# Nested attention with paired scores, streamed value products and rows prepared three batches ahead

## What was changed

The scores of both groups of a batch are issued one behind the other, from two row halves and to two banks, once both groups of the batch before have been exponentiated. In the value products the values (16 columns, a column of ones, zeros up to 32) are the stationary operand and the transposed exponentials are streamed; four heads go to four quarters of the output's partitions. The row sums come out of the ones column, so the exponentials no longer accumulate. ScalarE copies the 256 columns of a batch out, TensorE transposes them back, and VectorE inverts the sums and scales all eight heads at once. Rows are transposed three batches ahead, queries and keys stay two ahead, the masked keys go from one ahead to two. The order of the work on all four engines changes with it. Semaphores that moved between the stages are not shown, nor is the buffer of the sums, which is gone.

```diff
@@ -240,6 +238,8 @@
         mpick = sb("mpick", [128, 128])
         VA = [Eflat[:, 2048 + 512 * i:2560 + 512 * i].rearrange("p (h c) -> p h c", h=NH) for i in range(2)]
         OTr = Eflat[:, 3072:3584]
+        VN = [Eflat[:, 4608 + 256 * i:4864 + 256 * i].rearrange("p (h c) -> p h c", h=8) for i in range(2)]
+        OTn = Eflat[:, 5120:5376]
         bias1 = unit(4, [NH, 128])
         mneg = unit(5, [B, 128])
         mrow = unit(6, [B, 128])
...
@@ -249,7 +249,7 @@
         st62 = sb("st62", [128, 2, 6])
         rstd2 = sb("rstd2", [128, 2])
 
-        q2, k2, V2, h1 = ([valM[:, 2 * i + j, :] for j in range(2)] for i in range(4))
+        q2, k2, h1 = ([valM[:, 2 * i + j, :] for j in range(2)] for i in (0, 1, 3))
         O2, OT2, tmpx, tmpy = (valM[:, 8 + i, :] for i in range(4))
         qR, kR = ([rowM[:, 4 * i + 2 * j:4 * i + 2 * j + 2, :] for j in range(2)] for i in range(2))
         gob = valM[:, 12, :]
...
@@ -368,17 +368,19 @@
             std(3, 1, *std1)
             std(3, 1, *std2)
             keys(0, 0)
+            norm_bias(2, 0)
+            keys(1, 1)
 
             def body(b, par, known, it):
-                one, two, three, four = (known is None or known + n <= LAST for n in (1, 2, 3, 4))
-                if one:
-                    keys(b + 1, 1 - par)
+                two, three, four = (known is None or known + n <= LAST for n in (2, 3, 4))
+                if two:
+                    keys(b + 2, par)
                 if three:
                     residual(b + 3, 1 - par)
                 if four:
                     std(b + 4, par, *std1)
-                if two:
-                    norm_bias(b + 2, par)
+                if three:
+                    norm_bias(b + 3, 1 - par)
                 if four:
                     std(b + 4, par, *std2)
             over_batches(pool, body, 2)
...
@@ -401,6 +403,11 @@
                 act.wait_ge(st.s_T, u + 1)
                 wait(act, st.s_Of, u - 1)
                 nc.scalar.copy(PT[g % 2][:].rearrange("p j q -> p (j q)"), bP2[g % 2][:, :]).then_inc(st.s_Te, 1)
+
+            def evict_oc(n):
+                act.wait_ge(st.s_Of, n * 2 + 2)
+                wait(act, st.s_tb, n)
+                nc.scalar.copy(OTn, bO[:, 0:256]).then_inc(st.s_Oc, 1)
 
             def gated(n, par):
 
...
@@ -427,24 +434,25 @@
                     at = st.at(g, par)
                     act.wait_ge(st.s_mx, u + 1)
                     wait(act, st.s_T, u - 3)
-                    wait(act, st.s_rs, u - 3)
                     for j in range(4):
                         last = nc.scalar.activation(P4[at][:, j, :], bS[g % 2][:, 128 * j:128 * j + 128], ACT.Exp,
-                                                    bias=nmx[:, g % 2, j:j + 1], accum_out=sums[:, st.at(g, par), j:j + 1])
+                                                    bias=nmx[:, g % 2, j:j + 1])
                     last.then_inc(st.s_exp, 1)
-                    if not (known == 0 and g == 0):
-                        evict_t(b, g - 1)
-                    if g == 0 and (known is None or known + 3 <= LAST):
-                        gated(b + 3, 1 - par)
-                    if g == 1 and (known is None or known + 2 <= LAST):
-                        evict_qk(b + 2, par)
+                if known != 0:
+                    evict_oc(b - 1)
+                evict_t(b, 0)
+                if known is None or known + 2 <= LAST:
+                    evict_qk(b + 2, par)
+                if known is None or known + 3 <= LAST:
+                    gated(b + 3, 1 - par)
+                evict_t(b, 1)
 
             def run(follow):
                 evict_qk(1, 1)
                 over_batches(act, body, 2)
                 if follow is not None:
                     follow(7)
-                evict_t(B, -1)
+                evict_oc(LAST)
             return start, run
 
         def nest_dve(dve, link, follow):
...
@@ -458,6 +466,9 @@
                 link(V_.tensor_scalar(nwT[:], wideT[:], nwb[:, 0:1], None, ALU.mult))
                 link(V_.tensor_scalar(nbT[:], wideT[:], nwb[:, 1:2], None, ALU.mult))
                 link(V_.tensor_scalar(gwide, wide[:], gates[:, 1:2], None, ALU.mult))
+                for i in range(2):
+                    V_.memset(VN[i][:, :, st.dh + 1:32], 0.0)
+                    V_.memset(VN[i][:, :, st.dh], 1.0)
                 V_.tensor_tensor(gob, gwide, st.bo[:], ALU.mult).then_inc(st.s_cst, 1)
 
             def stats(n, par, src, six, out2, s_st, s_mv):
...
@@ -494,20 +505,20 @@
 
             def evict_v(par, job):
                 dve.wait_ge(st.s_V, job + 1)
-                V_.tensor_tensor(V2[par], bV[:, 0:128], st.bv[:], ALU.add).then_inc(st.s_Ve, 1)
-
-            def evict_o(b, g, par):
-                while g < 0:
-                    g += NS
-                    b = b - 1
-                    par = 1 - par
-                at = st.at(g, par)
-                dve.wait_ge(st.s_Of, b * NS + (g + 1))
-                dve.wait_ge(st.s_rs, b * NS + (g + 1))
-                w = 4 * st.dh
-                V_.tensor_tensor(O2[:, w * g:w * g + w].rearrange("p (j d) -> p j d", j=4),
-                                 bO[:, 0:w].rearrange("p (j d) -> p j d", j=4),
-                                 rs[:, at, :].unsqueeze(2).to_broadcast([128, 4, st.dh]), ALU.mult).then_inc(st.s_Oe, 1)
+                V_.tensor_tensor(VN[par][:, :, 0:st.dh], bV[:, 0:128].rearrange("p (h d) -> p h d", h=8),
+                                 st.bv[:].rearrange("p (h d) -> p h d", h=8), ALU.add).then_inc(st.s_Ve, 1)
+
+            def evict_o(n):
+                OA = bY1[:, 0:256].rearrange("p (h c) -> p h c", h=8)
+                inv = rs[:, 0:2, :].rearrange("p g j -> p (g j)")
+                reach = wide[:].rearrange("p (h d) -> p h d", d=st.dh)[:, :, 0]
+                dve.wait_ge(st.s_tb, n + 1)
+                V_.reciprocal(inv, OA[:, :, st.dh]).then_inc(st.s_rsr, 1)
+                dve.wait_ge(st.s_rsr, n + 1)
+                V_.tensor_tensor(inv, inv, reach, ALU.mult).then_inc(st.s_rs, 1)
+                dve.wait_ge(st.s_rs, n + 1)
+                V_.tensor_tensor(O2.rearrange("p (h d) -> p h d", h=8), OA[:, :, 0:st.dh],
+                                 inv.unsqueeze(2).to_broadcast([128, 8, st.dh]), ALU.mult).then_inc(st.s_Oe, 1)
 
             def evict_ot(n):
                 dve.wait_ge(st.s_ot, n + 1)
...
@@ -521,19 +532,6 @@
                 dve.wait_ge(st.s_res, n * 2 + 2)
                 dve.wait_ge(st.s_ye, n + 1)
                 V_.tensor_tensor(xrow(n), xrow(n), tmpy, ALU.add).then_inc(st.s_x, 1)
-
-            def invert(b, g, par):
-
-                while g < 0:
-                    g += NS
-                    b = b - 1
-                    par = 1 - par
-                at = st.at(g, par)
-                dve.wait_ge(st.s_exp, b * NS + (g + 1))
-                V_.reciprocal(rs[:, at, :], sums[:, at, :]).then_inc(st.s_rsr, 1)
-                dve.wait_ge(st.s_rsr, b * NS + (g + 1))
-                reach = wide[:].rearrange("p (h d) -> p h d", d=st.dh)[:, 4 * g:4 * g + 4, 0]
-                V_.tensor_tensor(rs[:, at, :], rs[:, at, :], reach, ALU.mult).then_inc(st.s_rs, 1)
 
             def start(step):
 
...
@@ -573,56 +571,47 @@
                                  ALU.max, negate=True).then_inc(st.s_mx, 1)
 
             def body(b, par, known, it):
-                first = known == 0
                 one, two, three, four = (known is None or known + n <= LAST for n in (1, 2, 3, 4))
 
                 if known not in (0, 1):
-                    evict_o(b, -3, par)
-                if not first:
-                    top(b, 1, par)
-                if not first:
-                    invert(b, -1, par)
+                    evict_o(b - 2)
+                if three:
+                    inner_norm(b + 3, 1 - par)
+                if one:
+                    top(b + 1, 0, 1 - par)
+                    top(b + 1, 1, 1 - par)
+                if known is not None and known >= B - 4 and follow is not None:
+                    follow(2 * (known - (B - 4)))
                 if known not in (0, 1):
                     evict_ot(b - 2)
-                if three:
-                    inner_norm(b + 3, 1 - par)
+                if one:
+                    evict_v(1 - par, st.job_of_v(b + 1))
                 if four:
                     stats1(b + 4, par)
-                if known is not None and known >= B - 4 and follow is not None:
-                    follow(2 * (known - (B - 4)))
-
-                if not first:
-                    evict_o(b, -2, par)
-                if two:
-                    evict_h(b + 2, par, st.job_of_h(b + 2))
-                if one:
-                    top(b + 1, 0, 1 - par)
-                invert(b, 0, par)
+                if three:
+                    evict_h(b + 3, 1 - par, st.job_of_h(b + 3))
                 if known not in (0, 1):
                     evict_y(b - 2)
                 if four:
```

(96 more changed lines are left out.)

## What the kernel has to compute

```python
x = x + tanh(g_xattn[0]) * L0_xattn(layernorm(x), ctx, ctx, boxes, ...)      # stage 1
x = x + tanh(g_ffn[0])   * L0_ffn(layernorm(x), ...)                          # stage 2: nested attention
x = x + tanh(g_xattn[1]) * L1_xattn(layernorm(x), ctx, ctx, mask, ...)        # stage 3: relative bias
x = x + tanh(g_ffn[1])   * L1_ffn(layernorm(x), ...)                          # stage 4: 8 experts, top 2

def L0_ffn(x, ...):                      # rows come in 4 parts; part e sees d // 2**e columns
    for e in range(4):
        xn = layernorm(x[:, part e], norm_w, norm_b)
        m = d // 2 ** e
        q, k, v of part e = xn[..., :m] @ (q_w, k_w, v_w)[:, :m].T + (q_b, k_b, v_b)
    attn = softmax(einsum('bhqd,bhkd->bhqk', q, k) * d ** -0.5)     # h = 8 heads, 16 wide
    o = einsum('bhqk,bhkd->bhqd', attn, v)                          # heads side by side: b, t, 128
    for e in range(4):
        m = d // 2 ** e
        out of part e = pad(o[:, part e, :m] @ o_w[:m, :m].T + o_b[:m]) + x[:, part e]
```

## Where the time went without the edit

| | before |
|---|---|
| median of the runs | 803.06 us (803.02 to 809.41) |
| the profiled execution: own time, span | 803.53 us, 801.4 us |
| TensorE (PE) busy, share of the span | 654.5 us, 82% |
| VectorE (DVE) | 527.6 us, 66% |
| ScalarE (ACT) | 473.2 us, 59% |
| GpSimd (POOL) | 221.8 us, 28% |
| exponentials of the nested stage, first and last start | 410.3 us, 514.5 us |

### Its profile

The page is one execution under the profiler, slowest core; times in us unless marked ns, Lnnn a source line. Parts: engine busy times, 40 slices in busy tenths (PEclk is TensorE's granted clock), DMA queues, the critical chain, the costliest instruction groups (busy, mean ns, idle before and its releaser), DMA issues.

```text
span 801.4 us, 15608 instructions
## 1 busy us (share of the span) xinstructions
PE 654.5 (82%) x4716; PEld 488.2 (61%) x4716; DVE 527.6 (66%) x1610; ACT 473.2 (59%) x1365; POOL 221.8 (28%) x324
## 2 busy tenths in 40 slices
PE   0565989999999999999789999988878878863761
PEld 0243767777778777878766776755554645543540
DVE  4543767777877777757756778767888788752220
ACT  2144777676777777665426778667866667630220
POOL 2311101111111110000335665222243354323354
PEclk9986999999999999999999999989999899865895
DMA  8312222222222222222108100000000000002222
GB/s 271 89 29 42 52 49 55 56 56 56 56 51 51 50 52 54 51 49 50 38 4 306 23 0 1 1 11 7 5 19 10 17 20 14 6 26 62 34 20 20
DMA packets 57121, 37.29 MB, mean 47 GB/s; under 512 B 6981, under 2 KB 54510, under 8 KB 56432
## 3 DMA queue, kind: packets, MB, share of 16 engines
q1 hardware_dynamic: 53744, 34.55, 18.1%
q0 software_dynamic: 3328, 2.13, 1.9%
HBM read 15.63 MB, written 5.32 MB: 26 GB/s over the span
## 4 chain that ended last, share of the span: by engine, by line
PE 45%; DVE 13%; SPq 12%; ACT 9%; issue 9%; DMA 7%; POOL 2%; DVEq 0%; ACTq 0%; POOLq 0%
SPq L1454 10%; PE D L1887 7%; PE S L634 4%; PE O L634 3%; PE O L1887 3%; ACT kZ L844 3%; DMA G<-Gc 3%; DMA out_dram<-pad 3%; PE A L1020 3%; ACT Gc L1586 3%; PE S L1020 3%; PE A L1887 2%; PE T L1937 2%; PE T L1063 2%; PE S L1887 2%
## 5 line engine op out<-in xcount | busy, mean ns | idle before, releaser
L1607 ACT ACTIVATE Pe<-S,nmx 128x128 f32<-128x128 f32 x256 | 74.1, 389 | 70.9 <-DVE nmx L1805 70.7
L844 ACT ACTIVATE kZ<-kZ,nmx 128x128 f32<-128x128 f32 x256 | 81.8, 395 | 57.3 <-DVE nmx L920 57.3
L1887 PE MATMUL D<-pad,Wblk 32*128 32x512 f32 x128 | 69.1, 661 | 14.7 <-ACT Gc L1586 14.5
L1887 PEld LDWEIGHTS O<-Vs,PT 128*128 128x128 f32 x512 | 66.6, 194 | 21.0 <-issue 14.8
L1887 PE MATMUL O<-Vs,PT 128*128 128x65 f32 x512 | 66.3, 273 | 11.4 <-DVE Os L1772 11.4
L1887 PE MATMUL T<-pad,Wblk 32*128 32x512 f32 x128 | 69.1, 661 | 0.0
L1529 POOL TENSOR_TENSOR rstd<-mv,epst 128x1 f32<-128x1 f32 x16 | 7.7, 480 | 206.3 <-DVE mv L1739 206.3
L781 POOL TENSOR_TENSOR pad<-rowM,hm_rel 128x512 f32<-128x512 f32 x32 | 33.2, 1057 | 91.4 <-ACT rowM L815 74.6
L1613 ACT COPY PT<-T 128x512 f32<-128x512 f32 x63 | 38.4, 609 | 29.9 <-PE T L1937 29.9
L1760 DVE TENSOR_TENSOR kZ<-A,bk 128x256 f32<-128x256 f32 x64 | 26.9, 421 | 42.6 <-ACT qS L1577 42.6
L1829 DVE SCALAR_TENSOR_TENSOR Pe<-G,Pe 128x512 f32<-128x512 f32 x64 | 44.1, 689 | 14.4 <-ACT Pe L1607 10.7
(11 more groups left out here) (243 smaller groups left out, 1770.0 us busy)
## 6 DMA issues: line engine op xcount, KB each, us to landing
G<-Gc SPq DMA_DIRECT2D x256, 64.0 KB
ctxS<-ctxT_dram SPq DMA_DIRECT2D x32, 64.0 KB, 2.3
slot_rows<-blank SPq DMA_DIRECT2D x1, 1048.0 KB, 7.6
pad<-slot_rows SPq DMA_DIRECT2D x8, 131.0 KB, 2.8
pad<-rel_bias_dram SPq DMA_DIRECT2D x1, 1024.0 KB, 4.7
pad<-mask_dram SPq DMA_DIRECT2D x1, 1024.0 KB, 6.9
G<-W_e_dram SPq DMA_DIRECT2D x1, 1024.0 KB, 8.9
G<-V_e_dram SPq DMA_DIRECT2D x1, 1024.0 KB, 12.3
```

The lines of the kernel that those rows point to most:

```text
L844: last = nc.scalar.activation(P4[g][:, j, :], P4[g][:, j, :], ACT.Exp, bias=nmx[:, g % 2, j:j + 1])
L1607: last = nc.scalar.activation(Pe[g % 2][:, j, :], bS[g % 2][:, 128 * j:128 * j + 128], ACT.Exp, bias=nmx[:, g % 2, j:j + 1])
L1887: return M(o, l, r, start=start, stop=stop)
```

## On the chip

New time over old: 1.0167, so slower.

The changed kernel took 820.57 us (median of four runs, 818.95 to 824.27) against 806.23 us for the kernel before, timed beside it (803.02 to 813.38): a ratio of 1.0167, with a 95% interval from 1.0102 to 1.0232. It is slower, by 1.0 to 2.3%. The profiled execution took 818.95 us, with a span of 816.8 us. Each ratio in this document is taken over the fast executions of both kernels, without the few slow ones, so it need not be the quotient of the two medians.

The account below looks back on a forecast made before the run. The prediction took VectorE's fixed order, not TensorE, to set the nested stage's pace at about 5.4 us a batch; 0.75 us saved on some 13 batches, about 10 us, less a longer last batch, gave 793 us, range 784 to 801.

Parts of the forecast that it names:

- TensorE is the limit before, and is relieved: Nested stage: TensorE, busy all 31.00 us of a five-batch window, would no longer be the limit after the change.
- The estimate of 4.2 to 4.7 us of TensorE work a batch: Nested stage: from some 6.2 us, scores save about 1.2 and value products 1.1; transposing back costs 0.3.
- VectorE's order sets the pace at 5.4 us: Nested stage: VectorE's 4.9 us of work a batch plus dependent waits of about 0.2 us each set the pace.
- 4.8 had been estimated: Nested stage: ScalarE loses the sum reads and gains an eviction of 256 columns, for 4.8 us of work.
- The longer last batch: End of the nested stage: a longer last batch gives back slightly from the gain of about 10 us.
- The way to slower: Nested stage: scores, maxima, exponentials, late evictions in one serial 6.6 us loop, 6 us more, 809 us; slower by over 1%: 0.08.

## Review

### Why the prediction was wrong

The forecast was 793 us with a range from 784 to 801; measured were 820.57 us against 806.23 for the kernel before. The main cause, as far as the runs part it, is that the scores of both groups are issued together, with the order of work that this brings. Before, the two groups ran half a batch apart: the scores of group 0 of a batch started at 465.03 us, the exponentials of group 1 of the batch ahead at 465.08 us. After, there is one line across the engines: a batch's scores, both row maxima, then the way out of an older batch (copy, projection, its scaling, transposing back), and the next scores behind them. A batch takes 6.35 to 6.39 us at full clock instead of 6.14, and TensorE, now idle about a fifth of the time, is clocked down in part of it (0.89 on average from 440 to 502 us instead of 1.00). With the pairing alone put into the kernel before, it took 868.18 us, a ratio of 1.0693 (1.0604 to 1.0782); there VectorE and ScalarE kept the order that was made for scores half a batch apart, so the direction carries over and the size does not. With the streamed value products alone it took 814.79 us, a ratio of 1.0070 (1.0027 to 1.0112), with batches of 6.12 us at full clock. The changed kernel differs from this last one in the pairing, in the order of all four engines and in rows prepared one batch earlier; no run parts these three.

- **TensorE is the limit before, and is relieved.** Right in direction. Its busy time in a five-batch window of 31 us fell from 31.0 to 25.2 us, the scores of the stretch from 440 to 502 us from 23.1 to 12.0 us and the value products from 19.7 to 7.9 us. The estimate of 4.2 to 4.7 us of TensorE work a batch was a little low: 4.9 to 5.1 us at full clock. But with the streamed value products alone, which took 1.1 us a batch less than before, the batch went only from 6.14 to 6.12 us: behind TensorE another limit stood close. The Trainium skill, "TensorE: Matmul & The Clock Gate", Part 3 on row and column tiling, says that products in different parts of the array run at the same time. By that rule, the trace agrees: both row halves took 1.13 us, where one took 1.12 us before.
- **VectorE's order sets the pace at 5.4 us.** This is the step that failed. The forecast took the pace from the sum of one engine's work and its short waits. VectorE had 4.4 to 5.3 us of work in full-clock batches of 5.8 to 6.9 us, and ScalarE 4.4 to 4.6 us (4.8 had been estimated), so no engine's sum was the limit. The pace came from a loop across engines. In the slower kind of batch it ran: scores 1.1 us, normalisation ahead of the maxima, maxima and the copy behind them, projection, second value products, row transpose, scaling of the projection, transposing back, probability transposes, queries and keys, next scores. In the chain of work that ended last from 440 to 500 us all of it was TensorE's before; after, the maxima, the copy and the scaling on VectorE are among its parts. No single wait that was tried was the cause. With the normalisation moved behind the maxima the full-clock mean was 6.26 us, with an own place for the transposed-back outputs 6.35, with both 6.53, and with another order of the same operations 6.1 to 6.2. Each cut brought up another wait.
- **The clock was left out.** With idle TensorE the granted clock fell to half in stretches. With products added that nobody reads, two of 256 columns a batch, ten batches in a row ran at clock 1.00. They took 64.4 us, against 61.6 us before and 68.8 us in the changed kernel: about 2.8 us for the order and 4.4 for the clock, by one trace each. The Trainium skill, in Part 1 of the same page, says that the engine's default state is throttled and that activity releases it. By that rule the trace agrees in direction: what fell was the clock of an engine that had been made idler. It does not follow busy time alone here, as with the transposed-back outputs in their own place TensorE was busy for 24.9 of 31 us and kept 1.00 from 440 to 502 us.
- **The longer last batch.** The forecast gave it a slight cost. From the last nested exponentials to the first of the next stage 11.3 us became 13.9 us, and 14.4 us with the streamed products alone. That the way out of a batch has more steps, and that at the end nothing hides them, is the likely reason and not shown: with pairing alone, which adds no step, it was 18.1 us.
- **The way to slower.** The forecast named one serial loop of scores, maxima, exponentials and late evictions, of 6.6 us and 809 us in all, and gave slower by over 1% a chance of 0.08. A serial loop did come, with a price near that (6.35 to 6.39 us a batch at full clock), but with other members: the exponentials were done before the next scores could start (at 476.3 us for scores at 479.17 us, in one slow batch), and the way out of an older batch stood in their place. It left the clock out too.

What stays open: the two spans differ by 15.4 us, and the nested stage has 6.7 of them and the handover 2.6. The other 6.1 us lie in stages whose code is the same (first exponentials 1.2 us later, stage 1 between its first and last exponentials 348.6 instead of 345.4 us, the later stages 1.6 us more). Stage 1 measured 345.9 to 352.2 us in the traces of the other kernels, so that of before was the shortest of ten, and the kernel before itself took 800.6 to 820.1 us in its runs. Whether any of those 6 us belong to the change was not settled. Nor was it settled why the kernel with streamed products alone is 0.7% slower. Its nested stage is 2.0 us shorter and its handover 3.1 us longer, which leaves 1.1 us; in its trace stage 1 took 4.1 us more and the next attention stage 5.7 us more than before, with the same operations in them.

### What to carry to other kernels

When one engine is full and the change relieves it, the next limit need not be the next engine's sum: follow one batch around all engines in the new order, with every wait and everything that stands ahead in each queue, and compare that length with the old pace. Two sets of buffers in use half a batch apart are an overlap; issuing both together saves TensorE time (1.0 us a batch here) and gives the overlap away. And an engine that has been made idler can lose its clock: here that was about 4.4 of the 7.2 us by which ten batches grew.

### What the runs showed of the hardware

- VectorE's normalisation (tensor with two per-partition scalars, 128x128, SBUF to SBUF) took 0.34 us, and 1.16 us when it started 0.03 us before GpSimd's 1.04 us product. The Trainium skill, "SBUF — State Buffer", section "SBUF: two separate sides", says that some VectorE operations and those of GpSimd share a pair of ports as an exclusive lock, taken for a whole instruction by the one that starts first, so that the other blocks until it is done. By that rule the trace agrees that one was held: the normalisation ended 0.09 us after GpSimd's product. It does not agree on which: the normalisation's row starts first, and it was the one held.
- In the kernel with pairing alone the clock stayed at 0.50 for six batches in a row, 461.60 to 524.53 us, although the profile has TensorE busy for 9.6 of 10.2 us and 9.7 of 10.8 us in them. Slow products filled the waits, and the full clock did not come back within those batches.
- With the added products of 256 columns, two a batch, the clock was 1.00 at a TensorE busy time of 28.02 us in 31 us; in the kernel with streamed products alone it was at 1.00 with 29.87 us of 31, and with an own place for transposing back even with 24.91 us of 31. The changed kernel had 25.18 us of 31 at 0.89. Products at half clock take longer and so count as more busy time (the paired scores 2.08 instead of 1.13 us). In these kernels the busy share alone does not tell whether the clock falls.
